# Zeros for the place of x3 written by ScalarE's queue during the histogram, and one write of x4 fewer in layer 0's dense pass

## The chip, the cores and the metric

The kernel runs on one core of a Trainium2 chip. A core has five engines that take their instructions in order, each from its own queue: TensorE (PE), VectorE (DVE), ScalarE (ACT), GpSimd (POOL) and SyncE (SP). They meet through semaphores. DMAs can be issued from SP, ACT and POOL; they run on the core's 16 DMA engines. The metric is the device time of one execution in microseconds, here the median of three.

## The reference

Four graph layers run over 50000 nodes with 128 features, with 25000 edges (`src`, `dst`); `dst` is sorted. The third layer uses each edge in both directions.

```python
x = _layernorm(x + _L0_gnn_ref(x, src, dst, ...))         # linear part + messages summed over dst
x = _layernorm(x + _L1_gnn_ref(x, W, b, src, dst))        # mean of the neighbours, relu(h @ W.T + b)
x = _layernorm(x + _L2_gnn_ref(x, edge_index, ...))       # attention over both directions and a loop, elu
x = _layernorm(x + _L3_gnn_ref(x, node_vec, src, dst, ...))  # attention over dst, no loop
return x
```

A node that no edge touches gets nothing from its neighbours, so its four layers are a chain of row operations. In layer 3 such a node adds zero, and its x4 is only the layer norm of x3.

## The kernel before

The kernel computes all nodes first as if no edge touched them, and then overwrites the rows of the nodes that edges do touch. It works in stages, and all engines meet at a barrier between them: `build_constants`, `build_isolated` (layers 0 to 2 of every node, 98 chunks of 512 rows), `build_sort`, `build_layer0`, `build_layer1`, `build_layer2` twice (by destination and by source), `build_layer3`. Each edge stage has 49 chunks of 512 edges.

Two tables in HBM matter here. `row2` has 272 words a node. `big` has 528 words a node: columns 0 to 131 are the place of x3, columns 132 to 263 the place of x4 (the kernel's output is taken from there), and columns 264 to 527 hold what the isolated pass left for the end of layer 2. A row of the x3 place is 528 bytes, and rows lie 2112 bytes apart. Layer 3 reads the place of x3 only for nodes that an edge touches, and layer 2's scatters have written those.

`build_sort` has a first half, the histogram (L977 to L990: DVE makes one-hot rows for 196 steps of 128 edges, and PE adds them up), and a second half, the rank loop of 196 steps (L892 to L1051). In it PE updates running counts, ACT copies them out of PSUM (L928 once, then L940) and adds up what PE looked up (L950), DVE makes the one-hots and, each fourth step, the positions (L1047), and POOL scatters the records (L865, 8 DMAs a group of 4 steps). ACT has nothing to compute in the histogram. There it issues 25 DMAs (L923) that write zeros from a tile `blank` into columns 136 to 271 of `row2`: 24 of them with 2048 rows from 128 partitions, the last with 848 rows from 53 partitions. Only behind them in its queue stands the wait on `updated` (L926) and the first copy (L928), on which the rank loop starts. At the end of its stage ACT waits for all of them to have landed (L954). Meanwhile SP loads the first four groups of keys and attributes, and POOL fetches 98 columns of `node_vec` (L685).

`build_layer0` does two things at once. Its edge part goes through PE, ACT and DVE in 49 steps; SP loads the records (L1091, L1094) and stores the new rows (L1328), POOL gathers and scatters. Beside it class `Finish` does a dense pass over all nodes in 49 steps of 1024 rows: SP loads 1 MB from `big` (L1204, `l_f_row`), ACT and DVE finish layer 2 for isolated nodes and take the layer norm twice in one, and `write_back` (L1206 to L1212) stores the result, x4, into each of the places in `into`. Before the change these are two: the place of x3 and the place of x4. So each step issues two DMAs of 1024 rows, the last step two of 848 rows from 106 partitions.

SP issues in this order within a step: the load of `l_f_row`, the writes of `l_f_y`, the loads of `rec` and `near`, the store of `out` into `x1_slot` (its name in the rows is `x_slot`). In the rows `row2` is called `row` and `x1` is called `x`. A helper `run_chunks` runs the steps with the lags given, and `Chunk.landed(amount, back)` is the count of a semaphore that is increased by `amount` on each turn of a buffer.

Of the kernel before, what the change touches and what calls it, by code (L numbers as in the profile page):

```python
# [12 lines left out]
D = 128  # L13
# [20 lines left out]
UNIT = D + 4  # L34
BIG, BIG_P = 4 * UNIT, 2 * UNIT
# [27 lines left out]
def run_chunks(eng, n, ring, lags, body, base=0):  # L63

    deep = max(lags)
    before = base // ring

    def at(i):  # L70
        return [Chunk(i - k + base, (i - k) % ring, (i - k) // ring + before, ring) if 0 <= i - k < n else None
                for k in lags]

    lo = -(-(deep + ring) // ring)
    hi = max(lo, (n - 1) // ring)
    for i in range(min(lo * ring, n + deep)):
        body(at(i))
    if hi > lo:
        with eng.Fori(lo, hi) as turn:
            for p in range(ring):  # L80
                body([Chunk(turn * ring + (p - k + base), (p - k) % ring, turn + ((p - k) // ring + before), ring)
                      for k in lags])
    for i in range(hi * ring, n + deep):
        body(at(i))
# [634 lines left out]
def build_sort(nc, g, w, T, A):  # L719
# [9 lines left out]
    with ExitStack() as ctx:  # L729
        P = Phase(nc, ctx, "sort")  # L730
# [27 lines left out]
        at = P.sb("at", [LE, GR, 2, GT], I32)  # L758
        out_d = P.sb("out_d", [LE, GR, GT, REC_X], I32)
        pad = P.sb("pad", [1, REC_X], I32)  # L760
        ZR = 16
        blank = P.sb("blank", [128, ZR, ROW2 - ROW2_X])
        blanked = P.sem("blanked")
# [15 lines left out]
        def group(c):  # L779

            s = c.slot // GT
            return Chunk(c.turn * GR + s, s, c.turn, GR)

        with nc.Block() as block:
# [128 lines left out]
            @block.scalar  # L913
            def _(act):
                nc.scalar.preload_act_table_set(ACT_SET)
                ac = nc.scalar.activation
                act.wait_ge(made, 1)
                n_blanks = 0
                for at in range(0, N, 128 * ZR):
                    rows = min(128 * ZR, N - at)  # L920
                    lanes = rows // ZR
                    assert rows == lanes * ZR
                    act.dma_start(T.row2[at:at + rows, ROW2_X:ROW2].rearrange("(p t) c -> p t c", t=ZR), blank[0:lanes, :, :])\  # L923
                       .then_inc(blanked, 16)
                    n_blanks += 1
                act.wait_ge(updated, 1)  # L926
                for k in range(2):
                    last = ac(running[:, 0, k, :], ps_run[k][:, 0:NQ], ACT.Copy)  # L928
                last.then_inc(run_copied, 1)

                def step(cs):
                    c, done = cs
                    act.drain()
                    if c is not None and not (isinstance(c.i, int) and c.i == TT - 1):
                        act.wait_ge(updated, c.i + 2)

                        if c.has(1):
                            act.wait_ge(looked, c.count(1))
                        for k in range(2):
                            last = ac(running[:, (c.slot + 1) % 2, k, :], ps_run[k][:, 0:NQ], ACT.Copy)  # L940
                        last.then_inc(run_copied, 1)
                    if done is not None:
                        gr = group(done)
                        t = done.slot % GT
                        act.wait_ge(looked, done.count())

                        if t == 0 and gr.slot_used():
                            act.wait_ge(rec_ready, gr.count(GR))
                        for k in range(2):
                            last = ac(junk_a[:, k, :], ps_look[k][done.slot % 2][0:LE, 0:NQ], ACT.Relu,  # L950
                                      bias=less[:, 0:1], accum_out=found_a[:, gr.slot, k, t:t + 1])
                        last.then_inc(summed, 1)
                run_chunks(act, TT, RING, [0, 1], step)
                act.wait_ge(blanked, 16 * n_blanks)  # L954

            @block.vector
            def _(dve):
# [50 lines left out]
                def step(cs):  # L1008
# [27 lines left out]
                    if done is None:  # L1036
                        return
                    c, gr = done, group(done)
                    t = c.slot % GT
                    if t != GT - 1:  # L1040
# [116 lines left out]
def turns(n, slot, ring):  # L1157

    return (n - slot + ring - 1) // ring


class Finish:
# [59 lines left out]
    def add(self, dve, c):  # L1222
        c = self.quarter(c)
        dve.wait_ge(self.exped, c.count())
        if c.slot_used():
            dve.wait_ge(self.stored[c.slot], c.landed(32, 1))
        self.nc.vector.scalar_tensor_tensor(self.y[:, c.slot, :, 0:D], self.row[:, c.slot, :, 0:D], 0.0,
                                            self.row[:, c.slot, :, D:2 * D], ALU.max, ALU.add)

# [35 lines left out]

    def done(self, sp):
        for s in range(self.RING):
            sp.wait_ge(self.stored[s], 32 * turns(self.n, s, self.RING))


def build_layer0(nc, g, w, T, A):
# [8 lines left out]
    with ExitStack() as ctx:  # L1280
        P = Phase(nc, ctx, "l0")
        S = Slots(P, nc, g, w, T.rec_d, REC_X, n, False)
        R = S.RING
        F = Finish(P, nc, g, w, T.big[:, BIG_P:BIG_P + 2 * D], (T.big[:, 0:UNIT], T.big[:, UNIT:2 * UNIT]))
        assert F.n == n and R % F.RING == 0
        xd = P.sb("xd", [128, R, TPC, D])
        out = P.sb("out", [128, R, TPC, D])
# [19 lines left out]
        with nc.Block() as block:  # L1307
            @block.sync
            def _(sp):
                def step(cs):  # L1310
                    if cs[0] is not None:
                        F.load(sp, cs[0])
                    if cs[2] is not None:
                        F.write_back(sp, cs[2])
                    c = cs[0]
# [8 lines left out]
                    if c is not None:  # L1324
# [4 lines left out]
                          .then_inc(saved[c.slot], 16)  # L1329
                run_chunks(sp, n, R, [IDX, SAVE, F.SAVE], step)  # L1330
                F.done(sp)
                for s in range(R):
# [87 lines left out]
            def _(act):  # L1420
# [3 lines left out]
                def step(cs):  # L1424
# [34 lines left out]
                    if f_root is not None:  # L1459
                        F.root(act, f_root)  # L1460
                    if f_exp is not None:
# [955 lines left out]
def build_program(nc, A, stage="all"):  # L2417
    g = Sizes(A["x"].shape[0], A["src"].shape[0])
    T = Tables()
    T.x = A["x"]  # L2420

    def table(name, shape, dt=F32):
        return A[name] if name in A else nc.dram_tensor(name, shape, dt).ap()
    T.x1, T.y1, T.row2, T.x1_slot = table("x1", [g.N, D]), table("y1", [g.N, D]), table("row2", [g.N, ROW2]), table("x1_slot", [g.ED, D])
    T.big = A["big"]
    T.keys = table("keys", [2, g.ED], I32)
    T.rec_s = table("rec_s", [g.ED + 2, 2], I32)
    T.rec_d = table("rec_d", [g.ED + 2, REC_X], I32)
    T.xs_edge = table("xs_edge", [g.ED, D])
    with ExitStack() as ctx:  # L2430
        P = Phase(nc, ctx, "w")
        T.ends, T.kind = P.sb("ends", [g.LE, 2, g.TT], I32), P.sb("kind", [g.LE, g.TT], I32)
        T.ew, T.nv = P.sb("ew", [g.LE, g.TT]), P.sb("nv", [g.LE, g.TT])
        w = build_constants(nc, P, g, T, A)
        order = ["iso", "sort", "l0", "l1", "l2d", "l2s", "l3"]
        last = len(order) if stage == "all" else order.index(stage) + 1
        for s in order[:last]:
            {"iso": lambda: build_isolated(nc, g, w, T, A), "sort": lambda: build_sort(nc, g, w, T, A),
             "l0": lambda: build_layer0(nc, g, w, T, A), "l1": lambda: build_layer1(nc, g, w, T, A),
             "l2d": lambda: build_layer2(nc, g, w, T, A, False),  # L2440
             "l2s": lambda: build_layer2(nc, g, w, T, A, True), "l3": lambda: build_layer3(nc, g, w, T, A)}[s]()
# [27 lines left out]
```

## Time and profile before

| | us |
|---|---|
| median of three runs | 5233.67 (5229.65 to 5246.51) |
| the profiled execution, whole | 5223.79 |
| its span in the profile | 5222.1 |

| busy, share of the span | PE | DVE | ACT | POOL |
|---|---|---|---|---|
| | 71% | 71% | 53% | 66% |

The profile is of one execution. Its own time is 1.7 us above its span. Busy shares are means over stages that have different limits, so they say nothing of one stage. A DMA that SP or ACT issues shows twice: as an instruction of that queue (SPq, ACTq), with the time for which the queue was held by it, and as packets on the 16 DMA engines. The queue takes nothing else while it is held. PEclk is the TensorE clock that was granted, as a share of 2.4 GHz. "idle before <-releaser" is the time for which the engine stood still before the instruction, and what ended it.

### The profile page before, as it was taken

To read this page: it belongs to the slowest core of one execution; us is meant where nothing else is said; L and a number is where in the kernel's file an instruction comes from. 1 tells how busy PE (TensorE), PEld (TensorE's weight loads), DVE (VectorE), ACT (ScalarE), POOL (GpSimd) and SP (SyncE) were. 2 spreads that over 40 slices of the span, in tenths; PEclk is the share of its full clock that TensorE was granted. 3 is DMA by queue.
4 is the path that set the end of the run, shared out by engine and by line. 5 is a ranking of instruction groups with operands and counts; after the bars stand their busy time and mean duration, and the time that the engine had idled before them with its cause. 6 is when DMAs were issued, how large, how long until landed. Compare 5 with 4: busy or idle time off the path is not lost. (4 is left out here: it accounts for less than half of the span.)

```text
span 5222.1 us, 75823 instructions
## 1 busy us (share of the span) xinstructions
PE 3699.3 (71%) x15842; PEld 2507.2 (48%) x15842; DVE 3713.7 (71%) x13360; ACT 2761.2 (53%) x7455; POOL 3460.2 (66%) x3400
## 2 busy tenths in 40 slices
PE   2999868988499988577764555553555554888886
PEld 2777614555244444366654555553555552444443
DVE  3988799888488887455535777774777774777776
ACT  2999704877366666455542333332444443555554
POOL 3655273777556665477766777775777775677775
PEclk9999879999788888777765555555555555998888
DMA  5999991333478886333323333332333332222221
GB/s 79 348 344 342 302 233 43 108 106 104 118 211 221 218 219 181 92 89 93 92 73 80 110 106 108 109 106 67 81 80 80 80 80 47 48 52 49 51 49 33
DMA packets 1091496, 657.18 MB, mean 126 GB/s; under 512 B 561356, under 2 KB 966628, under 8 KB 1091225
## 3 DMA queue, kind: packets, MB, share of 16 engines
q1 hardware_dynamic: 884032, 361.07, 27.1%
q0 software_dynamic: 131712, 265.79, 16.7%
q10 hardware_dynamic: 75501, 27.80, 2.3%
q14 instruction: 195, 1.60, 0.1%
q8 instruction: 56, 0.92, 0.1%
HBM read 297.61 MB, written 385.47 MB: 131 GB/s over the span
## 5 line engine op out<-in xcount | busy, mean ns | idle before, releaser
L1133 POOL DMA_INDIRECT l_xd<-y,l_of x196 | 237.7, 1213 | 227.8 <-DVEq L1119 182.1
L908 PE MATMUL sort_look<-sort_running,sort_oh_row 128*128 128x391 f32 x784 | 367.1, 550 | 3.7
L542 POOL DMA_INDIRECT iso_xs<-x,w_ends x196 | 198.9, 1015 | 243.8 <-issue 129.7
L1857 PE MATMUL l2s_ps_cols<-l2s_pick,l2s_over 128*128 128x4 f32 x392 | 90.4, 301 | 279.0 <-DVE l2s_y L2040 276.8
L1857 PE MATMUL l2d_ps_cols<-l2d_pick,l2d_over 128*128 128x4 f32 x392 | 90.4, 301 | 271.4 <-DVE l2d_y L2040 269.2
L865 POOL DMA_INDIRECT rec_d<-sort_out_d,sort_at x196 | 198.2, 1011 | 126.1 <-DVEq L1050 72.8
L981 DVE TENSOR_SCALAR sort_oh_quot<-sort_iota_q,sort_quot 128x391 bf16<-128x391 f16 x784 | 278.4, 355 | 0.1
L1139 POOL DMA_INDIRECT x<-l_out,l_to x196 | 216.4, 1104 | 91.9 <-issue 58.2
L1133 POOL DMA_INDIRECT l_xs<-x,l_of x196 | 206.6, 1054 | 89.2 <-issue 58.3
L1139 POOL DMA_INDIRECT row<-l_out,l_to x196 | 213.4, 1089 | 72.3 <-issue 54.9
L908 PEld LDWEIGHTS sort_look<-sort_running,sort_oh_row 128*128 128x128 f32 x784 | 212.9, 319 | 97.2 <-issue 92.6
L1133 POOL DMA_INDIRECT l_xs<-big,l_of x196 | 198.3, 1012 | 92.1 <-issue 55.1
L1139 POOL DMA_INDIRECT big<-l_out,l_to x196 | 195.0, 995 | 85.9 <-issue 57.7
L1139 POOL DMA_INDIRECT big<-l2d_own,l2d_to x196 | 197.6, 1008 | 81.1 <-issue 57.6
L1139 POOL DMA_INDIRECT big<-l2s_own,l2s_to x196 | 195.2, 996 | 84.2 <-issue 58.5
L1545 ACT ACTIVATE l_out<-l_y,l_shift,l_rstd 128x128 f32<-128x128 f32 x588 | 241.0, 481 | 17.2 <-DVE l_shift L1538 16.2
L1857 PEld LDWEIGHTS l2s_ps_cols<-l2s_pick,l2s_over 128*128 128x128 f32 x392 | 110.3, 341 | 287.0 <-issue 261.6
L1133 POOL DMA_INDIRECT l2s_other<-row,l2s_of x196 | 198.0, 1010 | 71.7 <-issue 59.6
L1857 PEld LDWEIGHTS l2d_ps_cols<-l2d_pick,l2d_over 128*128 128x128 f32 x392 | 110.2, 341 | 279.4 <-issue 254.4
L1133 POOL DMA_INDIRECT l2d_other<-row,l2d_of x196 | 198.0, 1010 | 68.9 <-issue 59.0
L865 POOL DMA_INDIRECT rec_s<-sort_out_d,sort_at x196 | 203.7, 1039 | 59.8 <-issue 59.2
L685 POOL DMA_INDIRECT w_nv<-node_vec,w_ends x196 | 197.1, 1006 | 60.2 <-issue 60.2
(473 smaller groups left out, 14080.1 us busy)
## 6 DMA issues: line engine op xcount, KB each, us to landing
big<-iso_row SPq DMA_DIRECT2D x98, 528.0 KB
big<-l_f_y SPq DMA_DIRECT2D x96, 528.0 KB
l_f_row<-big SPq DMA_DIRECT2D x48, 1024.0 KB
row<-iso_row SPq DMA_DIRECT2D x98, 272.0 KB, 8.2
row<-sort_blank ACTq DMA_DIRECT2D x24, 1088.0 KB
iso_x_in<-x SPq DMA_DIRECT2D x98, 256.0 KB
x<-iso_x SPq DMA_DIRECT2D x98, 256.0 KB
y<-iso_y SPq DMA_DIRECT2D x98, 256.0 KB
```

Source lines behind the costliest of these rows:

```text
L542: pool.indirect_dma_start(xs[:, s, t, :], None, T.x, bass.IndirectOffsetOnAxis(ap=T.ends[:, 1, e * TPC + t:e * TPC + t + 1], axis=0), boun ...
L685: pool.indirect_dma_start(T.nv[:, j:j + 1], None, node_vec, bass.IndirectOffsetOnAxis(ap=T.ends[:, 0, j:j + 1], axis=0), bounds_check=boun ...
L865: pool.indirect_dma_start(table, bass.IndirectOffsetOnAxis(ap=at[:, c.slot, i, t:t + 1], axis=0), out_d[:, c.slot, t, lo:hi], None, bounds ...
L908: mm(here[k], oh_row[:, gr.slot, k, t:GE:GT], running[:, c.slot % 2, k, :], start=True, stop=False)
L981: last = v.tensor_scalar(oh_quot[:, s, k, :], iota_q[0:LE, :], cols(quot[:, k, :], c), None, ALU.is_equal)
L1133: pool.indirect_dma_start(out[:, c.slot, t, :], None, table, bass.IndirectOffsetOnAxis(ap=self.of[:, c.slot, which, t:t + 1], axis=0), bou ...
L1139: pool.indirect_dma_start(table, bass.IndirectOffsetOnAxis(ap=self.to[:, c.slot, t:t + 1], axis=0), rows[:, c.slot, t, :], None, bounds_ch ...
L1545: last = nc.scalar.activation(out[:, t, :], y[:, t, :], ACT.Identity, bias=shift[:, t:t + 1], scale=rstd[:, t:t + 1])
L1857: mm(over_rows[:, t, :], over[:, k, ts], pick[:, :], start=True, stop=True)
```

## The change

In the histogram ACT issues, behind each DMA that zeros a piece of `row2`, a second one that zeros the same nodes' place of x3 in `big`, from the same tile. In layer 0, `Finish` is given one place instead of two, and its counts of landed DMAs follow from the number of places.

```diff
@@ build_sort, ScalarE
                     act.dma_start(T.row2[at:at + rows, ROW2_X:ROW2].rearrange("(p t) c -> p t c", t=ZR), blank[0:lanes, :, :])\
                        .then_inc(blanked, 16)
-                    n_blanks += 1
+                    act.dma_start(T.big[at:at + rows, 0:UNIT].rearrange("(p t) c -> p t c", t=ZR), blank[0:lanes, :, 0:UNIT])\
+                       .then_inc(blanked, 16)
+                    n_blanks += 2
@@ Finish.add
-            dve.wait_ge(self.stored[c.slot], c.landed(32, 1))
+            dve.wait_ge(self.stored[c.slot], c.landed(16 * len(self.into), 1))
@@ Finish.done
-            sp.wait_ge(self.stored[s], 32 * turns(self.n, s, self.RING))
+            sp.wait_ge(self.stored[s], 16 * len(self.into) * turns(self.n, s, self.RING))
@@ build_layer0
-        F = Finish(P, nc, g, w, T.big[:, BIG_P:BIG_P + 2 * D], (T.big[:, 0:UNIT], T.big[:, UNIT:2 * UNIT]))
+        F = Finish(P, nc, g, w, T.big[:, BIG_P:BIG_P + 2 * D], (T.big[:, UNIT:2 * UNIT],))
```

ACT's queue where the histogram's fills end and the rank loop's first copies begin, before (`row` is the table `row2`, `sort_run` the running counts in PSUM):

```order
L915 ACT_TABLE_LOAD
L923 DMA row<-sort_blank 2048x1x136 x24
L923 DMA row<-sort_blank 848x1x136
L928 ACTIVATE sort_running<-sort_run 128x391 x2
L940 ACTIVATE sort_running<-sort_run 128x391 x4
L950 ACTIVATE sort_junk_a,sort_found_a<-sort_look,sort_less 128x391 x2
```

And the same place after the change, from the last full pair on (the 23 pairs ahead of it read alike):

```order
L923 DMA row<-sort_blank 2048x1x136
L925 DMA big<-sort_blank 2048x1x132
L923 DMA row<-sort_blank 848x1x136
L925 DMA big<-sort_blank 848x1x132
L930 ACTIVATE sort_running<-sort_run 128x391 x2
L942 ACTIVATE sort_running<-sort_run 128x391 x4
L952 ACTIVATE sort_junk_a,sort_found_a<-sort_look,sort_less 128x391 x2
```

Fifty DMAs now stand ahead of the first copy instead of 25, and behind the one of 848 rows there is another of 848 rows. Lines below L923 are two higher than before.

SP's queue in layer 0 at its last load of `l_f_row` and at its end, before:

```order
L1204 DMA l_f_row<-big 106x8x256
L1212 DMA big<-l_f_y 1024x1x132 x2
L1091 DMA l_rec<-rec_d 128x4x148
L1094 DMA l_near<-rec_d 128x4x1 x2
...
L1212 DMA big<-l_f_y 848x1x132 x2
L1328 DMA x_slot<-l_out 128x4x128 x3
L1307 UNCONDITIONAL_BRANCH
```

Each pair of writes becomes a single one there, and nothing else on SP changes its place.

## Rows read from the trace of the kernel before

**Rows 1.** stages: window, length, busy PE to POOL, PEclk, DMA share, GB/s.

```profile
653.00:838.00 185.00, 117.89 (x395) 24.28 (x396) 175.89 (x803) 1.28 (x1) 105.84 (x114) 0.82 0.65 165
838.00:1378.00 540.00, 459.00 (x1572) 287.27 (x1570) 417.83 (x1764) 395.59 (x1176) 401.82 (x392) 0.96 0.35 96
1378.00:2166.00 788.00, 658.83 (x1862) 295.48 (x1862) 598.60 (x2059) 479.07 (x1128) 454.13 (x392) 0.84 0.74 197
```

**Rows 2.** ACT's timeline, fills to rank loop: start, length.

```profile
660.21 102.56 ACTq L923 DMA_DIRECT2D row<-sort_blank  x25
840.44 0.88 ACT L928 ACTIVATE sort_running<-sort_run 128x391 f32<-128x391 f32 x2 [185.84 <-PE sort_run L889]
```

**Rows 3.** the fills, line 923: hold of ACT's queue, ns min/median/max.

```profile
L923 ACTq DMA_DIRECT2D row<-sort_blank x25: 684/4129/5908, 660.2 to 760.9; - x25
```

**Rows 4.** ACT's timeline, the fill of 848 rows.

```profile
760.89 1.88 ACTq L923 DMA_DIRECT2D row<-sort_blank  x1
```

**Rows 5.** busy time and DMA in pieces of the histogram.

```profile
700.00:740.00 40.00, 26.10 (x91) 5.42 (x92) 40.00 (x183) 0.00 (x0) 30.55 (x32) 0.88 1.18 281
...
772.00:792.00 20.00, 14.13 (x47) 2.76 (x46) 20.00 (x93) 0.00 (x0) 13.79 (x14) 0.84 0.09 17
792.00:838.00 46.00, 26.59 (x103) 6.68 (x104) 44.41 (x206) 0.00 (x0) 0.00 (x0) 0.95 0.00 0
```

**Rows 6.** DMA queues from 772 to 800 us: packets, MB, share.

```profile
q10 hardware_dynamic: 628, 0.34, 5.0%
```

**Rows 7.** PE's timeline at the start of the rank loop.

```profile
841.47 0.81 PE L899 MATMUL sort_run<-sort_oh_quot,sort_oh_lane 128*128 128x391 bf16 x2 [1.07 <-ACT sort_running L928]
```

**Rows 8.** the scatters of the sort, line 865: ns, first and last start.

```profile
L865 POOL DMA_INDIRECT rec_s<-sort_out_d,sort_at x196: 977/982/1492, 857.7 to 1376.4; - x196
...
DMA to landing us min/median/max: 2.1/2.4/4.3
```

**Rows 9.** windows in layer 0: steps, and a stretch of writes alone.

```profile
1541.78:1555.16 13.38, 11.75 (x39) 5.26 (x38) 12.22 (x43) 9.68 (x24) 9.32 (x9) 1.00 0.86 238
1555.16:1569.21 14.05, 13.53 (x33) 6.07 (x32) 11.83 (x42) 9.69 (x24) 9.86 (x10) 0.76 0.88 227
2048.30:2065.86 17.56, 16.62 (x47) 7.81 (x46) 10.90 (x35) 11.74 (x28) 8.14 (x7) 0.81 0.50 137
2065.86:2084.84 18.98, 14.11 (x30) 5.87 (x29) 12.95 (x44) 7.76 (x19) 8.96 (x8) 0.73 0.40 112
2101.00:2105.50 4.50, 4.50 (x13) 1.60 (x12) 4.33 (x13) 1.24 (x3) 3.39 (x2) 1.00 1.01 287
2149.00:2158.00 9.00, 0.00 (x0) 0.00 (x0) 0.00 (x0) 0.00 (x0) 1.96 (x2) 0.50 0.20 50
```

**Rows 10.** waits, 1500 to 1900 us: total, times, longest.

```profile
ACT l_hT L1444 <- PE l_ps L1400: 61.4, 28, 3.1
```

**Rows 11.** SP's timeline from 1900 to 2240 us.

```profile
2048.30 11.73 SPq L1212 DMA_DIRECT2D big<-l_f_y  x2
...
2133.88 11.34 SPq L1212 DMA_DIRECT2D big<-l_f_y  x2
2145.34 16.02 SPq L1328 DMA_DIRECT2D x_slot<-l_out  x3
```

**Rows 12.** SP's timeline, second write of the pair at 2048 us.

```profile
2057.04 2.99 SPq L1212 DMA_DIRECT2D big<-l_f_y  x1
```

**Rows 13.** DVE's wait for the records, 2048 to 2085 us.

```profile
DVE l_same L1105 <- DMA l_near<-rec_d: 8.2, 1, 8.2
```

**Rows 14.** the write of layer 0, line 1212.

```profile
L1212 SPq DMA_DIRECT2D big<-l_f_y x98: 534/572/10572, 1439.6 to 2134.6; - x98
```

**Rows 15.** the stores into x1_slot, line 1328.

```profile
L1328 SPq DMA_DIRECT2D x_slot<-l_out x49: 399/619/14058, 1474.8 to 2160.5; - x49
...
DMA to landing us min/median/max: 4.0/4.3/18.7
```

**Rows 16.** POOL's timeline at layer 0's end.

```profile
2150.30 0.98 POOL L1139 DMA_INDIRECT x<-l_out,l_to  x1 [0.30 <-issue]
```

## The prediction

> **What bounds the kernel now.** I read the stages first, because each ends in a barrier and has its own limit [rows 1]. The change touches three stretches: the histogram (653 to 838 us), the rank loop (838 to 1378 us), and layer 0 (1378 to 2166 us).
>
> In the histogram DVE sets the time (175.9 of 185 us busy) and ACT computes nothing. But ACT's queue isn't idle. Its 25 fills hold it from 660.2 to 762.8 us [rows 2]. Then it waits, and its first copy runs at 840.4 us, when PE has the running counts. So ACT has 840.4 - 762.8 = 77.6 us of slack, and this is all the cover there is for more fills. A full fill holds the queue 4.13 us [rows 3]. That isn't the time of an instruction, it is the time in which the DMA engines take 2048 rows: 2048 x 544 bytes in 4.13 us are 270 GB/s, and from 700 to 740 us, where nearly nothing but fills runs, the DMA engines are busy throughout at 281 GB/s [rows 5]. The fills are bound by the DMA engines.
>
> The last fill, of 848 rows from 53 partitions, is another matter. It held ACT for only 1.88 us [rows 4], but from 772 to 792 us the core moved 17 GB/s at a DMA share of 0.09 [rows 5], and 628 rows of this queue came in there [rows 6]. A share of 0.09 is little more than one of 16 engines (1/16 is 0.06; POOL's fetches make the rest). At 17 GB/s it takes 31 rows of 544 bytes a us, so all 848 rows need up to 27 us.
>
> The rank loop starts on ACT: PE's first update stood still 1.07 us until ACT's first copy [rows 7]. Its end is POOL's: from 857.7 us to the end of the last scatter at 1377.4 us it issues 391 of them [rows 8], each 0.98 us with 0.3 us of issue ahead [rows 16], 500 of 520 us. So a loop that starts late ends as much later. There is no slack to take it up.
>
> Layer 0 has a DMA share of 0.74 at 197 GB/s [rows 1], which looks near a bound. It isn't one. In its middle the shortest step takes 13.38 us at full clock with 238 GB/s; a step at a granted clock of 0.76 takes 14.05 us with 227 GB/s [rows 9]. In the list of waits from 1500 to 1900 us no DMA appears at all; among the longest is ACT's for PE, 61.4 us in 28 steps [rows 10]. Two places differ. At 2048.3 us SP's pair of writes held the queue 11.73 us [rows 11], the records behind it came late, and DVE waited 8.2 us [rows 13]; the two steps there took 17.56 and 18.98 us [rows 9]. At the end, the two writes of 848 rows held SP 11.34 us, and the three stores behind them 16.02 us more, to 2161.4 us [rows 11]. The last store landed 4.0 us after its issue [rows 15], 2165.4 us, and this is where the stage ends. POOL's last scatter was over at 2151.3 us [rows 16].
>
> **Part 1: 25 more fills on ACT.** 24 are of 2048 rows of 528 bytes. The trace has no such fill, so I bound it. Like the fills of 544 bytes: 4.13 us each. Like layer 0's own writes of 528-byte rows in a stretch with hardly anything beside them, 287 GB/s [rows 9]: 2048 x 528 bytes / 287 GB/s = 3.77 us. I take the middle, 3.9 us, since the row size is that of the second and the source tile and the zeros that of the first. 24 x 3.9 = 93.6 us (90.5 to 99.1). The fill of 848 rows into `row2` then starts at 760.9 + 93.6 = 854.5 us and is issued at 856.4 us. Already this is 16 us past 840.4.
>
> The last DMA, 848 rows into `big`, is queued behind it. Before, nothing stood there, so the trace of ACT doesn't show what it costs. SP's does. Layer 0's last two writes come from 106 partitions, and from 2149 to 2158 us, where the second write runs, the DMA share is 0.20 with POOL's scatters in it [rows 9]; the DMA issued behind each is held: one write for 10.57 us [rows 14], one store for 14.06 us [rows 15]. Each such write has 424 rows for each of two engines. So the hold is 12.3 us for 424 rows on an engine, and for 848 rows on one 24.6 us (21 to 28); the tail seen above gives 27. I take 25. The lower bound is that ACT isn't held at all, which is a rival below. ACT is free at 856.4 + 25 = 881.4 us, 41.0 us late.
>
> The Trainium skill, "DMA: Bandwidth & Descriptors", section "Why a DMA increments its semaphore by 16 and not by 1", says that a DMA of the SP or ACT queue is spread over the largest number up to 16 that divides the slowest dimension on both sides, and takes the lowest-numbered engines. By that 53 partitions get one engine, and both tails get the same one, so they follow each other; the 17 GB/s agree, and no run shows which engine it is. If the tail were spread over all 16 instead, the hold would be under 2 us and the whole sum about 23 us less.
>
> Behind ACT's fills in its queue stand the copies of the running counts, and PE, DVE (four one-hots ahead, then it stops) and POOL wait for those. So all 41 us pass into the stage. PE stands still for some 40 us; after a standstill its granted clock is 0.50 (2149 to 2158 us, [rows 9]), so I add 1 us (0 to 4) for a slower first group. The second tail, about 25 us on one engine, then runs beside the loop's first key loads, four groups of which landed long before; I count nothing, up to 5 us if it holds a group's loads. The histogram itself costs nothing more: DVE sets it, POOL's fetches are issued by 792 us, and their landing has 46 us in which the DMA engines were empty before [rows 5].
>
> **Part 2: 49 writes fewer on SP.** In the steady steps a write is hidden behind PE, ACT and DVE, so 47 of 49 give nothing [rows 10]. I price that at 0 (as a rival, up to 40 us). At 2048.3 us one write of the pair goes: the records are issued 3.0 us earlier [rows 12], and 1024 x 528 bytes less lie ahead of them, 1.9 us at 287 GB/s. DVE waits 8.2 - 4.9 = 3.3 us. I take 4.5 us of gain (0, if PE is late there anyway, to the 7.9 us by which the two steps exceed twice the mean of 14.3; that mean is 48 steps from 1439.6 to 2134.6 us [rows 14], less 8). At the end the second write of 848 rows goes, and one of the two holds with it. Of the three stores the first is held till about 2133.9 + 0.7 + 10.6 = 2145.2 us, the other two take 16.0 - 14.1 = 2 us more, and the last lands by 2151.3 us. Late next is POOL: 2151.3 + 2.4 us for a scatter to land [rows 8] = 2153.7. Gain 2165.4 - 2153.7 = 11.7 us (10 to 14). DVE's and SP's changed counts wait for half as much and cost nothing.
>
> **Sum.** +41.0 + 1.0 - 4.5 - 11.7 = +25.8 us. The profiled execution took 5223.8 us (a span of 5222.1 and 1.7 around it), so it would take 5249.6. It lies 9.9 us below the median of the runs; against the median it is 5233.7 + 25.8 = 5259.5, and this is the number I give. The bounds: least 34 (90.5 and 21) - 22 = +12, most 50 + 4 + 5 - 10 = +49, the most and least of all at once; likely +15 to +42.
>
> **Rivals.** *ACT isn't held behind the tail.* For it: the tail's own issue took just 1.88 us [rows 4], so ACT's queue can run ahead by 848 rows on one engine, and perhaps by two such. Against it: both holds on SP. The loop then starts at 856.4, +16.0 + 1 - 16.2 = +0.8 us, 5234.5: not slower. It decides by the start of the first copy: 857 or 881 us. *Layer 0 is slowed by its DMAs after all* (its longer steps have lower rates). If some 44 steps took 13.38 instead of 14.3 us, 40 us go, 25.8 - 40 = -14, 5219.5. Against it: no wait for a DMA in the middle, and the longer steps come with a lower clock. With the first rival too it would be 5195. *The second tail also slows the loop*: one sixteenth of every later load and scatter shares that engine for 25 us; if the first groups are held by it, up to +10 more, 5269.5.
>
> **How the numbers follow.** Main case 0.72, tail slows the loop too 0.07, ACT not held 0.15, layer 0 gains widely 0.06. A difference of 0.3% is 15.7 us, about what a measurement can tell here from none. The main case is slower by more than that except for its lowest end (0.03); the second is slower. The third is the same, but for a low end that isn't reached. Of the fourth 0.03 is faster and 0.03 the same. One in a hundred I add to faster. Slower 0.76, same 0.20, faster 0.04. The range reaches from the third case, 5234, to the main case's upper end, 5276; the main case's own is 5248 to 5276.
>
> **What would show it.** ACT's second-last fill begins near 854 us, and its last one holds the queue about 25 us; the first copy starts near 881 us instead of 840.4; POOL's last scatter of the sort lies 40 us later; DMA share is about 1 until 862 us, then near 0.09 for some 50 us with the loop on top. Layer 0's middle steps keep 13.4 to 15.4 us; the hold at its last load shrinks to about 9 us; its end is 12 us nearer to POOL's last scatter, and only one hold of about 10 us remains. I am wrong if the first copy starts before 860 us, or if the steps in the middle of layer 0 get shorter by more than 0.3 us.

## The result, and the profile after

| | before | after |
|---|---|---|
| median, us | 5232.93 (5225.94 to 5246.51, 6 runs) | 5269.11 (5258.77 to 5278.67, 6 runs) |
| ratio | | 1.0068, 95% interval 1.005 to 1.0087 |
| profiled execution, whole and span | 5223.79, 5222.1 | 5278.07, 5276.4 |

The changed kernel is slower by 36 us (26 to 46 by the interval). The prediction said 5259.5, with a range of 5234 to 5276. The profiled execution of before lies 9 us below its median and that of after 9 us above, so their difference of 54 us is larger than the one between the medians. The stages show where the time sits. Each begins with a table load on ACT (its first instruction there), and the lengths run from one to the next:

| stage, us | before | after | difference | predicted |
|---|---|---|---|---|
| all before the sort | 653.3 | 654.9 | +1.6 | 0 |
| histogram, until ACT's first copy | 187.1 | 236.4 | +49.3 | +41.0 |
| whole sort | 735.4 | 785.2 | +49.8 | +42.0 |
| layer 0, until the end of POOL's last scatter | 762.5 | 761.1 | -1.4 | -4.5 |
| layer 0, from there to layer 1 | 16.0 | 12.2 | -3.8 | -11.7 |
| layer 1; layer 2, both | 577.7; 1637.6 | 577.1; 1637.7 | 0 | 0 |
| layer 3 | 839.5 | 848.2 | +8.7 | 0 |

The two stages that the change touches give +44.6 us. The 8.7 us of layer 3 come up again with the last experiments. Nor does the 0 of layer 1 say how well a stage repeats: over all kernels of this document it took 572.8 to 585.4 us, with nothing in it changed.

**The histogram.** This is ACT's timeline in the profile of after, from the last full fills to the first copy (start, length, instruction, and in brackets the idle time and what ended it):

```profile
850.80 5.62 ACTq L925 DMA_DIRECT2D big<-sort_blank  x1
856.45 3.89 ACTq L923 DMA_DIRECT2D row<-sort_blank  x1
860.37 3.88 ACTq L925 DMA_DIRECT2D big<-sort_blank  x1
864.28 1.79 ACTq L923 DMA_DIRECT2D row<-sort_blank  x1
866.10 25.11 ACTq L925 DMA_DIRECT2D big<-sort_blank  x1
891.26 0.88 ACT L930 ACTIVATE sort_running<-sort_run 128x391 f32<-128x391 f32 x2 [235.11 <-issue]
```

It is the picture that [rows 2] and [rows 4] gave for before, with the predicted hold in it: the first fill of 848 rows costs 1.79 us, the second one behind it 25.11 us (predicted 25). The copy's releaser has turned from PE into "issue": nothing else was late. The windows of the same stretch, to be read beside [rows 5] (window, length, busy PE, PEld, DVE, ACT, POOL, PEclk, DMA share, GB/s):

```profile
760.00:840.00 80.00, 51.36 (x182) 11.48 (x181) 78.34 (x360) 0.00 (x0) 24.28 (x24) 0.87 0.97 265
840.00:860.00 20.00, 1.94 (x3) 0.45 (x2) 8.47 (x35) 0.00 (x0) 0.00 (x0) 0.50 1.05 276
860.00:880.00 20.00, 0.00 (x0) 0.00 (x0) 0.00 (x0) 0.00 (x0) 0.00 (x0) 0.50 0.60 140
880.00:900.00 20.00, 7.63 (x23) 4.67 (x24) 3.23 (x16) 5.47 (x15) 0.00 (x0) 0.62 0.07 18
```

The engines are full up to 868 us (279 GB/s from 864 to 868 us). From 872 us they move 18 GB/s at a share of 0.07, and no compute engine has work until ACT is free at 891 us. The new line's own row, and two rows of the list of waits from 838 to 1430 us (total, times, longest), which say who paid:

```profile
L925 ACTq DMA_DIRECT2D big<-sort_blank x25: 1902/4137/25112, 662.5 to 866.1; - x25
```

```profile
POOL rec_d L865 <- DVEq L1052: 120.3, 19, 114.9
...
PE sort_run L899 <- ACT sort_running L930: 50.3, 1, 50.3
```

PE's wait for the first copy was 1.07 us before [rows 7] and is 50.3 now, and POOL's longest wait in the loop went up from 66.7 to 114.9 us. Nothing of it is recovered: the last scatter of the sort ends 773.7 us after the stage's start instead of 724.1, +49.6.

**Layer 0.** The stage, the two steps around the last load of `l_f_row`, and then SP's timeline at the end, for [rows 1], [rows 9] and [rows 11]:

```profile
1440.10:2213.40 773.30, 658.49 (x1862) 295.18 (x1862) 599.34 (x2059) 478.97 (x1129) 451.66 (x392) 0.85 0.63 167
...
2102.30:2118.16 15.86, 14.81 (x46) 6.80 (x45) 10.90 (x35) 10.85 (x27) 7.52 (x7) 0.89 0.43 117
2118.16:2137.76 19.60, 15.47 (x34) 6.50 (x33) 12.97 (x44) 8.52 (x21) 8.96 (x8) 0.74 0.28 81
```

```profile
2183.77 0.73 SPq L1214 DMA_DIRECT2D big<-l_f_y  x1
2185.64 11.95 SPq L1330 DMA_DIRECT2D x_slot<-l_out  x3
2213.43 0.38 SPq L1093 DMA_DIRECT2D l_rec<-rec_d  x1
```

```profile
2200.17 0.98 POOL L1141 DMA_INDIRECT x<-l_out,l_to  x1 [0.30 <-issue]
```

The layer writes 26 MB less, its share falls from 0.74 to 0.63, and PE's busy time stays at 658 us. The two steps went from 17.56 + 18.98 to 15.86 + 19.60, 1.1 us less. DVE's wait for the records there is this row of its waits from 2100 to 2140 us, against 8.2 in [rows 13]:

```profile
DVE l_same L1107 <- DMA l_near<-rec_d: 6.0, 1, 6.0
```

At the end SP's queue is free at 2197.6 us, where the one hold left is 9.44 us ("x49: 372/405/9441" in the row of the stores, against 14058 in [rows 15]), and the last store needs at most 6.1 us to land. POOL's last scatter ends at 2201.2. But layer 1 starts at 2213.4. The waits of SP's queue from 2180 to 2220 us show how long SP stands at the barrier; before it was 0.2 us:

```profile
SPq L1309 <- PEq L1309: 9.7, 1, 9.7
```

Another engine was late by 9.7 us. The instructions of the barrier's line show which one. First POOL's and SP's before (each engine has a drain there before it passes the barrier; length in ns, then the start), then POOL's after:

```profile
L1307 POOLq DRAIN  x1: 9203/9203/9203, 2155.8 to 2155.8; - x1
L1307 SPq DRAIN  x1: 7/7/7, 2165.9 to 2165.9; - x1
```

```profile
L1309 POOLq DRAIN  x1: 9203/9203/9203, 2202.7 to 2202.7; - x1
```

POOL's drain takes 9.2 us. After the change it ends at 2211.9 us, and all engines pass the barrier at 2212.1. Before the change it ended at 2165.0 us and SP came at 2165.9, so SP was the last by only 0.9 us. The prediction had POOL done when its scatter landed, and that is the step in it that failed.

### The profile page after: what moved, and what is told of

It is laid out like the page before. It is cut to its first block and busy times, and to the rows that moved or that the text cites. A ratio compares the mean times of both kernels' runs of the same rounds, so it can differ in the third digit from the quotient of the medians.

```text
span 5276.4 us, 75735 instructions
## 1 busy us (share of the span) xinstructions
PE 3722.2 (71%) x15842; PEld 2519.7 (48%) x15842; DVE 3712.9 (70%) x13360; ACT 2759.7 (52%) x7455; POOL 3462.5 (66%) x3400
## 3 DMA queue, kind: packets, MB, share of 16 engines
q0 software_dynamic: 131712, 265.79, 17.3%
## 5 line engine op out<-in xcount | busy, mean ns | idle before, releaser
L982 DVE TENSOR_SCALAR sort_oh_lane<-sort_iota_l,sort_lane 128x128 bf16<-128x128 f16 x784 | 202.6, 258 | 79.0 <-PE sort_look L909 49.0
L1547 ACT ACTIVATE l_out<-l_y,l_shift,l_rstd 128x128 f32<-128x128 f32 x588 | 240.9, 481 | 15.8 <-DVE l_shift L1540 15.0
```

The costliest lines, as they stand in the source:

```text
L982: v.tensor_scalar(oh_lane[:, s, k, :], iota_l[0:LE, :], cols(lane[:, k, :], c), None, ALU.is_equal)
L1547: last = nc.scalar.activation(out[:, t, :], y[:, t, :], ACT.Identity, bias=shift[:, t:t + 1], scale=rstd[:, t:t + 1])
```

## The experiments

Ratios are to the kernel before, in runs on the same chip and interleaved. Stage lengths are of one profiled execution each. The diffs show the main lines of each edit; they start from the changed kernel unless the text says that it is the kernel before.

### One part alone: the fills without the dropped write

```diff
-        F = Finish(P, nc, g, w, T.big[:, BIG_P:BIG_P + 2 * D], (T.big[:, UNIT:2 * UNIT],))
+        F = Finish(P, nc, g, w, T.big[:, BIG_P:BIG_P + 2 * D], (T.big[:, 0:UNIT], T.big[:, UNIT:2 * UNIT]))
```

> The changed kernel, but layer 0 writes x4 into both places as before: the fills alone. Theory (the fills hold ACT's queue past the histogram, and layer 0's writes were nearly hidden): the sort stage, from ACT's table load at its start to the one of layer 0, takes 785 us as in the changed kernel (735.4 before), layer 0 takes 778.5 us as before, and the whole lies 50 us above the kernel before, 5 above the changed one. Rival (the writes in layer 0 cost more than their stage shows, by what they leave to later stages): more than 10 us above the changed kernel.

Measured: 5289.63 us (5287.86 to 5302.94), ratio 1.012 (1.0102 to 1.0139). These are its stages of sort and layer 0 (window, length, busy PE, PEclk, DMA share, GB/s):

```profile
654.20:1441.10 786.90, 581.03 (x1966) 0.89 0.52 138
1441.10:2219.40 778.30, 659.45 (x1862) 0.85 0.74 200
```

The sort is as late as with the whole change (+51.5), and layer 0 is what it was before (778.3 against 778.5): the parts separate cleanly, and the loss is the fills'. The whole time is a miss for me: it is 58 us above the kernel before where I had expected 50, and 20 us above the changed kernel, of which the stages account for 7 (1.7 and 5.0). 6.0 more are in layer 3 (854.2 against 848.2). So the mark that I had set for the rival, more than 10 us above the changed kernel, is met. Its reason isn't seen: layers 1 and 2 take what they took in the changed kernel (577.7 and 1636.6 us against 577.1 and 1637.7), and the last but one experiment keeps both writes and is as fast as the kernel that drops one.

### The fill of 848 rows made even

The last piece is cut into 768 rows from 48 partitions and 80 rows from 16, so that every DMA has a multiple of 16 partitions. The bytes are the same.

```diff
+                pieces = [(at, 128, ZR) for at in range(0, whole, 128 * ZR)]
+                pieces += [(whole, (even - whole) // ZR, ZR), (even, 16, (N - even) // 16)]
+                for at, lanes, deep in pieces:
```

> The changed kernel with each fill of 848 rows from 53 partitions cut in two, 768 rows from 48 partitions and 80 rows from 16. Theory (an uneven fill runs on one DMA engine, and the next DMA of the same queue is held until it is nearly done): no DMA of ACT is held longer than 6 us, the first copy starts near 868 us instead of 891, and the kernel is 24 us faster than the changed one, 12 to 15 us slower than before. Rival (the 25 us hold is the queue draining whatever is in it, some 100 thousand rows): the cut changes less than 5 us.

Measured: 5262.37 us (5255.47 to 5270.36), ratio 1.0061 (1.0045 to 1.0078). ACT's timeline in the same place:

```profile
859.79 3.88 ACTq L927 DMA_DIRECT2D big<-sort_blank  x1
863.71 3.82 ACTq L925 DMA_DIRECT2D row<-sort_blank  x1
867.56 2.26 ACTq L927 DMA_DIRECT2D big<-sort_blank  x1
869.85 2.95 ACTq L925 DMA_DIRECT2D row<-sort_blank  x1
872.83 1.02 ACTq L927 DMA_DIRECT2D big<-sort_blank  x1
873.90 0.89 ACT L933 ACTIVATE sort_running<-sort_run 128x391 f32<-128x391 f32 x2 [217.84 <-issue]
```

The hold is gone. The first copy comes 219.1 us into the stage instead of 236.4, 17.3 us earlier, and the sort takes 768.5 us instead of 785.2. It isn't the whole 25 us: up to 874 us the DMA engines are still busy with what was queued (a share of 0.65 from 872 to 874 us), and the four small pieces took 10.1 us. So of the 49.3 us some 17 belong to the shape of the small DMA, and 32 are there with an even shape too. I had expected 24 us from the cut; the stage gave 17, and the kernel is 31 us above the kernel before where I had expected 12 to 15.

### The fills on SP's queue

The fills of the place of x3 go to SP, behind its first four groups of loads; ACT's queue is as before the change.

```diff
+                def first(cs):
+                    step(cs)
+                    done[0] += 1
+                    if done[0] == GR:
+                        for at in range(0, N, 128 * ZR):
+                            rows = min(128 * ZR, N - at)
+                            sp.dma_start(T.big[at:at + rows, 0:UNIT].rearrange("(p t) c -> p t c", t=ZR),
+                                         blank[0:rows // ZR, :, 0:UNIT]).then_inc(x3_blanked, 16)
```

> The changed kernel, with the 25 fills of the x3 place issued by SP behind its first four groups of loads instead of by ACT; ACT keeps its own 25. The same bytes in the same stretch. Theory (it is the held queue of ACT that costs, not the bytes): ACT's first copy starts within 3 us of 841 us unless its own last fill is held past 840, the loop's start moves by under 5 us, SP's loads for the fifth group come 40 to 50 us later than before and are needed only about 40 us after the loop starts, so the sort stage takes 736 to 750 us and the whole is -5 to +10 us against before. Rival (the DMA engines' load in the histogram is what costs): the sort stage stays near 785 us.

Measured: 5266.07 us (5253.95 to 5271.41), ratio 1.0063 (1.0046 to 1.008). The row of ACT's fills, against [rows 3], then SP's timeline and three waits of the rank loop:

```profile
L934 ACTq DMA_DIRECT2D row<-sort_blank x25: 684/8122/9079, 661.7 to 830.8; - x25
```

```profile
835.21 47.72 SPq L833 DMA_DIRECT2D big<-sort_blank  x6
883.37 28.97 SPq L811 DMA_DIRECT2D sort_key_row<-keys  x2
```

```profile
ACT sort_running L951 <- PE sort_run L910: 145.4, 178, 38.5
...
PE sort_run L910 <- DVE sort_oh_quot L992: 76.7, 33, 37.6
DVE sort_lane_row L1027 <- DMA sort_key_row<-keys: 75.3, 33, 40.0
```

Each of ACT's unchanged fills now holds its queue 8.1 us instead of 4.1: the two queues share the engines. ACT still is ready in time (its copy comes at +187.1 us), but SP is busy until 883 us, and the uneven last fill then holds the key loads of the fifth group for 28.97 us. DVE waits for these keys 40.0 us, PE for DVE and ACT for PE. The loop stands still for some 38 us and the sort takes 774.2 us, +38.8. I had expected 736 to 750 us, and the rival, that the load on the DMA engines costs as much wherever it is issued, 785; neither came. My account had no place for the hold behind the uneven fill. The wait only changed its queue. What costs is bytes in front of something that is waited for.

### The last two writes of layer 0 made even

The kernel before, with its two writes of 848 rows each cut into 96 and 10 partitions.

```diff
+            if short:
+                k = tile.shape[0] // 16 * 16
+                sp.dma_start(rows[0:k], tile[0:k]).then_inc(self.stored[c.slot], 16)
+                sp.dma_start(rows[k:], tile[k:]).then_inc(self.stored[c.slot], 16)
```

> The kernel before, with the two last writes of layer 0's dense pass (848 rows, 106 partitions) cut into 96 and 10 partitions each; nothing else changes. It frees SP's queue at the stage's end. Theory (behind SP's store comes POOL, whose sequencer needs some 10 us more after its last scatter has landed, so the stage ends about 12 us after that scatter whatever SP does): SP's last store is issued before 2150 us instead of 2161, and the stage ends 3 to 4 us earlier (16.0 us from POOL's last scatter to layer 1's first instruction become 12 to 13), 0.1% faster or unclear. Rival, my recorded step (POOL is done when its last scatter lands, 2.4 us after the issue): the stage ends 11 to 12 us earlier.

Measured: 5229.03 us (5217.6 to 5243.87), ratio 0.9997 (0.9985 to 1.001). SP's last store is issued by 2140.5 us instead of 2161.4, 21 us earlier, so the holds came from the uneven shape. Yet from POOL's last scatter to layer 1 it still is 12.0 us, nearly the 12.2 us of the changed kernel, where one hold was left. SP was not the late one here either. The rival, which was my recorded step (11 to 12 us), is out.

This kernel also tells which DMA makes the two long steps around the last load of `l_f_row`, since that load is still uneven in it. They are where they were (17.56 and 18.98 in [rows 9]):

```profile
2048.80:2066.30 17.50, 16.56 (x47) 7.71 (x46) 10.91 (x35) 11.72 (x28) 8.16 (x7) 0.80 0.50 137
2066.30:2085.20 18.90, 14.30 (x38) 6.21 (x37) 13.84 (x46) 8.07 (x20) 8.95 (x8) 0.82 0.41 113
```

### Only 12 of the 24 fills

The kernel before, with both writes of layer 0, and added to it on ACT's queue only the first 12 full fills of the place of x3.

```diff
+                    if at < 12 * 128 * ZR:
+                        act.dma_start(T.big[at:at + rows, 0:UNIT].rearrange("(p t) c -> p t c", t=ZR), blank[0:lanes, :, 0:UNIT])\
+                           .then_inc(blanked, 16)
```

> Layer 0 writes x4 to both places as before the change; the place of x3 gets 12 of its 24 full fills on ScalarE's queue and no 848-row fill. My theory (the fills cost only what ScalarE's queue has no slack for, and the hold behind the uneven last fill): 12 x 4.14 = 50 us of added issues and one hold of 25 us behind the uneven fill of the table, 75 us, against about 77 us between ScalarE's last issue and the wait that releases its first copy in the kernel before, so the first copy starts 187 to 192 us after the stage's start and the sort stage takes 735 to 742 us; whole kernel 5230 to 5245 us. Rival (the extra 6.5 MB cost the histogram's other transfers time in any case): the sort stage is some 25 us longer, 760 us, and the kernel near 5258 us.

Measured: 5233.78 us (5212.98 to 5246.47), ratio 1.0006 (0.9987 to 1.0025). ACT's timeline:

```profile
763.40 51.63 ACTq L923 DMA_DIRECT2D row<-sort_blank  x13
840.86 0.89 ACT L932 ACTIVATE sort_running<-sort_run 128x391 f32<-128x391 f32 x2 [185.62 <-PE sort_run L889]
```

ACT's queue is free at 815.0 us and then waits for PE as before; the copy comes at +186.9 us, and the sort takes 735.9 us against 735.4. The 26 MB of the change cost 50 us, 13 of these MB (12 fills; my expectation wrongly had 6.5) cost nothing: it isn't the bytes as such, it is the slack of 77.6 us. One more point of my expectation was wrong: with nothing issued behind the uneven fill there was no hold, so the twelve fills used 52 us of the slack and not 75.

### The fills spread over the rank loop

One write in layer 0, and one fill of 1024 rows behind each group's attribute loads on SP (the last one cut evenly), none on ACT.

```diff
+                    for part_of, lanes in pieces:
+                        sp.dma_start(part_of[:, 0:UNIT].rearrange("(p t) c -> p t c", t=8), blank[0:lanes, 0:8, 0:UNIT])\
+                          .then_inc(x3_blanked, 16)
```

> One write per group in layer 0 as in the change, but the fills of the place of x3 go onto SyncE's queue in the rank loop, one of 1024 rows behind each group's attribute load (49 of them, the last cut into 96 and 10 partitions), none in the histogram. My theory (the loop's DMA engines have room, what costs is a fill that stands ahead of the first copy): sort stage 735 to 740 us, layer 0 770 to 774 us as with the change, kernel 5222 to 5232 us. Rival (13 MB more in the loop slow its indirect writes, loads and waits): sort stage 745 to 770 us, kernel 5235 to 5260 us.

Measured: 5228.06 us (5218.19 to 5236.69), ratio 1.0002 (0.9989 to 1.0015); sort 739.6 us, layer 0 772.2. The loop takes the same bytes (26 MB; my expectation wrongly had 13) for 4 us at the most: the first copy is on time and the last scatter +4.1, and in two more profiles with these fills, below, +1.5 and +1.4. In front of the first copy they cost 50. The change as a whole, with nearly all of its loss taken away, is worth nothing that these times can tell from none.

### The last load made even too

As the kernel above, and in `Finish` the last load and the last write of 848 rows are cut into 96 and 10 partitions. The diff shows the load; the write is cut in the same way. It was timed twice.

```diff
+        if self.short(c):
+            k = tile.shape[0] // 16 * 16
+            sp.dma_start(tile[0:k], rows[0:k]).then_inc(self.loaded[c.slot], 16)
+            sp.dma_start(tile[k:], rows[k:]).then_inc(self.loaded[c.slot], 16)
```

> As e8_fills_in_loop, and the last load and the last write of the dense pass of layer 0 (848 rows on 106 partitions) cut into 96 and 10 partitions. My theory (an uneven transfer loads the first two engines and holds what is issued behind it): the stall of 17.6 + 19.0 us around the last load falls to some 29 us, the end of the stage gives 3 us more, and since gpsimd's drain of some 9 us sets the end the remainder of the freed SyncE time buys nothing: layer 0 760 to 768 us, kernel 5212 to 5225 us. Rival (the stall is the latency of the chain and not the uneven load): layer 0 as in e8_fills_in_loop within 3 us.

> The text of e9_loop_and_even once more, for a tighter interval of its ratio to the kernel before. My theory by the stages: sort +1.5 us, layer 0 -16.8 us, so 5212 to 5222 us, a ratio of 0.997 to 0.998. Rival: the first result was luck of TensorE's clock, and the median is at 5228 us or above.

Measured: 5217.48 us (5206.78 to 5237.42), ratio 0.9985 (0.997 to 1.0001), and in the second timing 5216.17 us (5200.53 to 5235.92), ratio 0.9972 (0.9958 to 0.9986). Layer 0 took 761.7 and 760.3 us. The two steps around the last load in the first of them, against 17.56 and 18.98 in [rows 9]:

```profile
2047.02:2060.42 13.40, 11.77 (x39) 5.26 (x38) 12.18 (x43) 9.70 (x24) 9.71 (x9) 1.00 0.47 118
2060.42:2074.70 14.28, 12.51 (x41) 5.62 (x40) 12.34 (x39) 10.59 (x26) 8.66 (x8) 1.00 0.32 91
```

The stall around the last load is gone, 8.9 us of it. With the last writes cut and the load left uneven it had stayed (17.50 and 18.90 us), so it came from the load. SP's longest wait at the end, in the waits from 2115 to 2155 us, is now

```profile
SPq L1333 <- PEq L1333: 16.8, 1, 16.8
```

and the way from POOL's last scatter to layer 1 is 12.1 us.

### The even cuts without the dropped write

The kernel before, with both writes and no fill of the place of x3, and only the last load and the last two writes cut.

```diff
-            sp.wait_ge(self.stored[s], 32 * turns(self.n, s, self.RING))
+            short = 16 * len(self.into) if s == (self.n - 1) % self.RING else 0
+            sp.wait_ge(self.stored[s], 16 * len(self.into) * turns(self.n, s, self.RING) + short)
```

> The kernel before with both writes per group and no fill of the place of x3; only the last load and the last two writes of the dense pass of layer 0 (848 rows on 106 partitions) are cut into 96 and 10 partitions. My theory (the loss at the end of layer 0 is the uneven transfers and gpsimd's drain, the second write costs nothing): sort 735 us; around the last load 7 us less than before, at the end 4 to 6 us less, layer 0 763 to 768 us, within 4 us of e9_loop_and_even, kernel 5214 to 5226 us. Rival (the dropped write itself gave e9 its gain): layer 0 as in e5_even_writes, 770 to 774 us.

Measured: 5215.28 us (5205.91 to 5244.02), ratio 0.9975 (0.9957 to 0.9992), in the same runs as the second timing above. Sort 736.0 us, layer 0 763.7. The rival (770 to 774 us) is out. This kernel and the one above stand within 1 us of each other, though layer 0 is 2 to 3 us longer in this one and its sort 1 us shorter. So the 49 dropped writes together with the fills that replace them made no difference that these times can show. Both beat the kernel before and the changed one; this one has the least in it.

### The changed kernel again

> The changed kernel once more, unaltered. Its profile had a sort stage of 785.2 us, layer 0 of 773.3 and layer 3 of 848.2 (before: 735.4, 778.5, 839.5), although nothing in layer 3 was changed. My theory (layer 3 varies from run to run, by the clock that TensorE gets): sort 785 within 1 us, layer 0 within 3 us, layer 3 another number between 838 and 856. Rival (the change makes layer 3 slower): layer 3 again 848 within 1 us.

Measured: 5271.63 us (5266.48 to 5284.37), ratio 1.0093 (1.0062 to 1.0124). Sort 785.4 us, layer 0 773.8, layer 3 843.1 where the first profile had 848.2: the two touched stages repeat within 0.5 us, and layer 3 moved by 5.1 us with the same kernel. Over all profiles it lies between 839.5 and 854.2 us with nothing in it changed, and kernels with a sort stage as long as before have 847.5 and 853.3 as well. Two profiles, PE busy and granted clock in layer 3:

```profile
4428.20:5276.40 848.20, 671.90 (x2744) 0.86 0.23 47
```

```profile
4379.60:5232.90 853.30, 676.97 (x2744) 0.85 0.22 46
```

The first is the changed kernel, the second the one with 12 fills; the kernel before had 657.49 us of PE at 0.87. The same 2744 matmul records take longer at a lower clock. In 29 executions of the kernel before on one chip the shortest took 5204.07 us at a mean granted clock of 0.760, and the three longest 5241.18 to 5241.95 us at 0.749 to 0.752. That is the spread of this kernel, and why the stages say more than the total.

## Why the prediction was right, and where it was off

**The likeliest case was the one that happened**, and on the ground given: ACT's 77.6 us of slack are used up by fills, and the rest of the delay passes into the stage in full. The kernel with 12 fills shows the slack and the one with the even tail shows the hold. The hold was predicted as 25 us from SP's rows and measured as 25.11. The first rival, ACT not held, is out by that row: the copy came at 891 us and not 857.

**The fills cost 8.2 us more than I took**, the one mis-sized term of this part. I put 3.9 us for a fill of 528-byte rows, in the middle between 4.13 and 3.77. From the first fill to the first of 848 rows it took 100.7 us before and 202.5 after, so each added fill cost 4.24 us, above my upper bound of 4.13. The median of line 925 is 4.137 us, that of the fills in `row2` (line 923) 4.06: a row of 528 bytes takes as long as one of 544. The lower bound was read from writes of another source in a window of 4.5 us. The remaining 0.1 us a fill has two sources: this bound was a median where the sum wanted a mean (100.7 / 24 = 4.20 us before), and the holds at the start, where SP's and POOL's loads run too, are longer (up to 6.97 us). Had I taken the kernel's own fills as they stood, the sum would have been some 6 us nearer. The 1 us for a slower first group can't be told from the spread: in the four profiles with a late first copy (after, again, fills alone, even fill) the last scatter is 0.4 to 2.3 us later than the copy alone makes it.

**Layer 0 gave 5.2 us where I wrote 16.2.** At the last load, the records were issued 3.1 us earlier, as predicted (3.0), but the next link failed: DVE's wait fell from 8.2 to 6.0 us and not to 3.3, the two steps gave 1.1 us, and POOL's end 1.4 (and even that isn't safe: with 12 fills and both writes the same stretch took 757.6 us against 762.5). Taking away one of the two writes left the cause in place, which is the load of 848 rows on 106 partitions: with the last writes cut alone the stall stayed, with the load cut too it went. The prediction named the writes as what held the queue, and didn't ask what they were waiting for themselves.

**The step "Late next is POOL" failed.** The prediction had POOL done at 2151.3 + 2.4 = 2153.7 us, when its last scatter had landed. SP's part of the sum was right: its last store was to be issued by 2147.2 us, and counted from the last write it was by 2147.7. But POOL's queue then has its drain of 9.2 us, the same in before, after and every experiment. Layer 1 never started less than 12.0 us after POOL's last scatter, whether SP's last issue ended 15.8 or 20.4 us ahead of it:

| kernels, by the uneven writes at the end of layer 0 | from the last scatter's end to POOL's drain, us | to layer 1, us |
|---|---|---|
| two: before; fills alone; 12 fills | 4.5 | 16.0 |
| one: after, both profiles; even fill; fills on SP; fills in the loop | 1.5 to 1.6 | 12.2 |
| none: even writes; last load even, both profiles; even cuts with both writes | 1.4 | 12.0 to 12.1 |

So of SP's 11.7 us only 4 could be had, and the changed kernel got 3.8. Of these only 0.9 are SP's own, by which it was the last at the barrier before. The other 2.9 are POOL's: its drain began 4.5 us after its last scatter before the change and 1.6 after it. The table shows that this goes with the second uneven write; that the last scatter landed late because it shared DMA engines with that write is likely, but not shown.

The trace of before had the drain in sight. At the end of the sort, where SP has nothing to do, the last scatter ends at 1377.4 us [rows 8] and layer 0 starts at 1388.8, 11.4 us later, and this lies between:

```profile
L784 POOLq DRAIN  x1: 8569/8569/8569, 1379.0 to 1379.0; - x1
```

That the drain is what sets the end is read from its record, which ends 1.4 us before layer 1's first instruction in every kernel with one uneven write or none. In the three with two, SP's arrival at the barrier lies 1.4 us before it. What makes it last 9.2 us stays open; no kernel without it was tried.

**The middle of layer 0 gave nothing**, as said. The second rival, a general gain from fewer bytes, is out: between the starts of the 4th and the 39th store into `x1_slot` the same work took 506.6 us before and 510.1 after. Over all kernels it was 502.1 to 507.0 us with two writes a step and 502.1 to 510.1 with one. The third rival, a tail that slows the loop, is out too: first copy +49.3, last scatter +49.6, and at most 2.3 us between the two in any profile with a late copy.

**The total was nearer than the steps.** My sum of +25.8 is 19 us short of the stages' +44.6, 7.8 in the sort and 11.0 in layer 0, both in one direction. The medians say +36 (26 to 46), and +41 in the second timing, below the stages, and this brought the forecast within 10 us of the median. That is luck, not a merit of the sum. Why the medians lie 8 us below the stages of the one profile stays open, as do 13 us of the 20 by which the kernel with the fills alone lies above the changed one.

## What to carry to other kernels

An idle compute engine whose queue issues DMAs isn't free: its slack is the time between its last issue and the end of the wait behind it (77.6 us here), and added DMAs are paid in the time that the 16 engines need for their bytes (4.24 us here for a fill of 1.1 MB), from the moment that the slack is used. Put bulk writes where nothing that is waited for stands behind them, a piece per turn of a loop. Cut the last piece of an uneven table so that its partitions, but for a small rest, are a multiple of 16. Before counting a gain at a barrier, look in another stage for how long each engine needs after its last visible instruction.

## What the runs showed of the hardware

- A DMA of 53 partitions cost 1.79 us to issue, and the next one behind it held ACT's queue 25.11 us; behind such a DMA on SP's queue two loads of keys took 28.97 us. The Trainium skill, "DMA: Bandwidth & Descriptors", section "Why a DMA increments its semaphore by 16 and not by 1", has the reason: such a DMA goes to the largest number of engines up to 16 that divides its slowest dimension, which is one for 53 partitions and two for 106. The traces agree: behind 53 partitions 18 GB/s moved at a share of 0.07, behind 106 partitions in the kernel before 39 GB/s (2158 to 2160 us), and pieces of 48 and 16 partitions ended the hold.
- Two queues with large fills each took 8.1 us a fill where one alone took 4.1. The Trainium skill, "Trainium Kernel Development and Optimization", section "Key Constraints", says that all queues share the same 16 engines and a second one only saves time of issue; the trace agrees.
- GpSimd's drain at the barrier took 9.2 us at the end of layer 0 and 8.6 us at the end of the sort in every kernel, both behind indirect scatters, and nothing that SP did changed it.
- 29 executions of an unchanged kernel on one chip differ by up to 38 us, at mean granted clocks of TensorE between 0.748 and 0.760, and the longer ones have the lower clock in the main. On another chip, in 23 executions, the two go together less closely.
